# Heads 8 to 11 of a vision-transformer block on both partition halves: scores in six rounds instead of eight

**Profile.** The page is one execution under the profiler, slowest core; times in us unless marked ns, Lnnn a source line. Parts: engine busy times, 40 slices in busy tenths (PEclk is TensorE's granted clock), DMA queues, the critical chain, the costliest instruction groups (busy, mean ns, idle before and its releaser), DMA issues.

```text
span 80.4 us, 2496 instructions
## 1 busy us (share of the span) xinstructions
PE 74.0 (92%) x1021; PEld 63.9 (79%) x1021; DVE 49.2 (61%) x146; ACT 35.3 (44%) x80; POOL 14.1 (18%) x46
## 2 busy tenths in 40 slices
PE   4998999999999999999999999999999899998800
PEld 4978996898889999889877899879897698686400
DVE  4700398902789052797678548885385876999610
ACT  0069970800004904807941964268765564113100
POOL 2000017310004304000000000000033822761150
PEclk9999999999999999999999999999999999999997
DMA  1999999910030450023540003045443000000673
GB/s 11 309 412 316 300 333 323 361 39 0 0 107 13 43 50 7 9 101 32 50 116 6 8 0 106 0 41 53 44 42 37 0 8 0 0 0 4 135 174 103
DMA packets 17166, 7.42 MB, mean 92 GB/s; under 512 B 13746, under 2 KB 16292, under 8 KB 17156
## 3 DMA queue, kind: packets, MB, share of 16 engines
q1 hardware_dynamic: 16116, 4.86, 27.7%
q10 hardware_dynamic: 960, 2.26, 8.4%
q0 software_dynamic: 80, 0.15, 0.6%
HBM read 5.62 MB, written 1.65 MB: 90 GB/s over the span
## 4 chain that ended last, share of the span: by engine, by line
PE 76%; DVE 9%; DMA 6%; issue 1%; POOL 1%; ACT 1%; POOLq 1%; SPq 0%
PE ps L834 13%; PE ps L763 10%; PE ps L897 8%; PE ps L828 8%; DMA first<-first_in 6%; PE ps L868 6%; PE ps L917 6%; PE ps L881 5%; PE ps L751 5%; PE ps L912 4%; PE ps L743 4%; PE ps L817 2%; DVE stats L482 2%; PE ps L808 1%; PE ps L775 1%
## 5 line engine op out<-in xcount | busy, mean ns | idle before, releaser
L834 PE MATMUL ps<-hnT,wqk 96*128 96x256 f32 (+3 forms) x48 | 11.5, 382 | 0.0
L834 PEld LDWEIGHTS ps<-hnT,wqk 96*128 96x128 f32 (+1 forms) x48 | 8.8, 189 | 1.4 <-issue 0.3
L370 ACT ACTIVATE kdb<-ps,small 64x256 f32<-64x256 f32 x16 | 6.2, 465 | 7.9 <-PE ps L834 7.9
L763 PE MATMUL ps<-first,x_sb 128*128 128x192 f32 x48 | 8.3, 329 | 0.0
L287 POOL TENSOR_TENSOR rstd<-ve,mhalf 128x2 f32<-128x2 f32 (+1 forms) x4 | 3.0, 744 | 28.1 <-DVE ve L491 28.1
L763 PEld LDWEIGHTS ps<-first,x_sb 128*128 128x128 f32 x48 | 7.8, 196 | 0.1
L278 POOL TENSOR_TENSOR rstd<-ve,mhalf 128x2 f32<-128x2 f32 (+1 forms) x5 | 3.4, 682 | 24.8 <-DVE ve L491 24.8
L736 PE MATMUL ps<-idle 128*128 128x128 f32 x38 | 6.7, 338 | 1.0 <-DVE idle L642 1.0
L897 PE MATMUL ps<-vd,pT 102*32 102x102 f32 x256 | 7.3, 254 | 0.2 <-ACT pT L392 0.2
L736 PEld LDWEIGHTS ps<-idle 128*128 128x128 f32 x38 | 6.1, 246 | 1.6 <-DVE idle L642 1.0
L897 PEld LDWEIGHTS ps<-vd,pT 102*32 102x32 f32 x256 | 5.5, 109 | 1.7 <-issue 1.4
(11 more groups left out here) (118 smaller groups left out, 131.9 us busy)
## 6 DMA issues: line engine op xcount, KB each, us to landing
x_sb<-x_in ACTq DMA_DIRECT2D x1, 768.0 KB, 9.9
x_sb<-x_in SPq DMA_DIRECT2D x1, 768.0 KB, 11.3
v_scratch<-v_sb SPq DMA_DIRECT2D x4, 192.0 KB, 2.1
vd<-v_scratch SPq DMA_DIRECT2D x24, 32.0 KB, 2.8
out_patch<-fin SPq DMA_DIRECT2D x6, 96.0 KB, 2.3
first<-first_in ACTq DMA_DIRECT2D x1, 448.0 KB, 5.8
first<-first_in SPq DMA_DIRECT2D x1, 448.0 KB, 5.2
x_sb<-x_in SPq DMA_DIRECT2D x1, 384.0 KB, 7.1
```

Of the source, the lines that this page charges most:

```text
L370: sc.activation(patch_places(kdb[:, s, n]), by_image(qbB[64:P, 0:TOK]), ACT.Copy, scale=mask[0:64, n:n + 1])
L763: last = pe.matmul(embedB[s][:, t], patches[s][:, k, t:TOK:2], wtok[:, k], start=(k == 0), stop=(k == KC - 1))
L834: last = pe.matmul(dst[:, 0:n], wqk[0:C + c, c, col * P:(col + 1) * P], hnT[0:C + c, c, tokens(s):tokens(s) + n], start=(c == 0), stop=(c ...
```

**Starting point.**

- time, median of 3 runs: 82.63 us (82.28 to 82.83)
- the profiled execution: 82.21 us, its span 80.4 us
- granted TensorE clock: 0.993 of full speed
- TensorE matmul busy: 74.0 us, 92% of the span
- VectorE busy: 49.2 us, 61%
- ScalarE busy: 35.3 us, 44%
- share of TensorE in the chain that ended last: 76%
- ScalarE, key copies of heads 8 to 11 (L370): 16 of 465 ns
- ScalarE, exponentials (L385): 8 of 542 ns

**Reference program.**

```python
def _L0_attn_ref(x_q, w_qkv, b_qkv, w_out, b_out):
    qkv = jnp.einsum('bne,fe->bnf', x_q, w_qkv) + b_qkv          # E = 192
    qkv = qkv.reshape(b_sz, n, 3, NUM_HEADS, HEAD_DIM).transpose(0, 3, 2, 1, 4)   # 12 heads of 16
    q, k, v = (qkv[:, :, 0], qkv[:, :, 1], qkv[:, :, 2])
    q = q * SCALING
    attn = jnp.einsum('bhqd,bhkd->bhqk', q, k) + 1.0
    attn = jax.nn.softmax(attn, axis=-1)
    out = jnp.einsum('bhqk,bhkd->bhqd', attn, v)
    out = out.transpose(0, 2, 1, 3).reshape(b_sz, n, EMBED_DIM)
    return jnp.einsum('bne,fe->bnf', out, w_out) + b_out
...
h = _L0_tok_ref(x, W, b, pos_emb)                    # 64 images, 16 patches of 768 values -> 192
h = jnp.concatenate([broadcast(cls_tok), h], axis=1) # 17 tokens an image
h = h + _L0_attn_ref(_layernorm(h), ...)
h = h + _L0_ffn_ref(_layernorm(h), ...)              # a tree of 21 nodes, one path a token
```

**Modification.** The queries of heads 8 to 11 are held twice over the partitions: images of the first half of a group (t = 0) on partitions 0 to 63, those of the second half (t = 1) on 64 to 127; their keys likewise. So the projection of the last 64 channels is made apart for queries and keys and for each half of the tokens, into the output partitions of that half, and the class token's column is projected once more for the lower half. The scores of these heads take the lower rows for images 0 to 7 and the upper rows for images 8 to 15. The six rounds alternate between the row halves, and the scores lie in two banks instead of three. A half of the exponentials is made in two activations instead of one. ScalarE's copies of these heads' keys and queries go over 128 partitions and half the columns.

```diff
-        qb = sb("qb", [64, ST, QPAD])
-        kdb = sb("kdb", [64, ST, QH, SC])
+        qb = sb("qb", [P, ST, HC8 + 16])
+        kdb = sb("kdb", [P, ST, QH, HC8])
...
-        kaB, qaB, qbB = ps[:, 7], ps[:, 5], ps[:, 6]
-        scB = ps[:, 2:5, 0:SB * NT]
+        kaB, qaB = ps[:, 7], ps[:, 5]
+        kbB, qbB = ps[:, 6, 0:P + 4], ps[:, 6, 256:256 + P + 4]
+        scB = ps[:, 2:4, 0:6 * BW]
...
                 for n in range(QH):
-                    sc.activation(patch_places(kdb[:, s, n]), by_image(qbB[64:P, 0:TOK]), ACT.Copy, scale=mask[0:64, n:n + 1])
+                    sc.activation(half_places(kdb[:, s, n]), half_images(kbB[:, 0:P]), ACT.Copy, scale=mask4[:, n:n + 1])
...
-                shifted = dif[:, s % 2].rearrange("p (q g r) -> p g q r", q=Q, g=4)
-                sc.activation(ex[:, i].rearrange("p (g c) (h k) -> p g (c h k)", g=2, k=NT).rearrange("p g (q r) -> p g q r", q=Q),
-                              shifted[:, 2 * i:2 * i + 2], ACT.Exp, bias=1.0).then_inc(exp_done, 1)
+                shifted = dif[:, s % 2].rearrange("p (u b r) -> p u b r", u=2, b=6)
+                by_q = ex[:, i].rearrange("p (g c) w -> p g (c w)", c=2).rearrange("p g (q r) -> p q g r", q=Q)
+                sc.activation(by_q[:, 0:2], shifted[:, :, 2 * i:2 * i + 2], ACT.Exp, bias=1.0)
+                sc.activation(by_q[:, 2], shifted[:, i, 4:6], ACT.Exp, bias=1.0).then_inc(exp_done, 1)
...
+            def project_rest(s, dst, col):
+                W = slice(col, col + 64)
+                for c in range(2):
+                    for t in range(2):
+                        n = P if s or t == 0 else P + 1
+                        last = pe.matmul(dst[64 * t:64 * t + 64, 0:n], wqk[0:C + c, c, W],
+                                         hnT[0:C + c, c, tokens(s) + t * P:tokens(s) + t * P + n], start=(c == 0), stop=(c == 1))
+                if s == 0:
+                    for c in range(2):
+                        last = pe.matmul(dst[0:64, P:P + 4], wqk[0:C + c, c, W], hnT[0:C + c, c, CLS:CLS + 4], start=(c == 0), stop=(c == 1))
+                return last
...
                 project_tokens(s, qaB, 0)
-                project_tokens(s, qbB, 2).then_inc(pe_q, 1)
+                project_rest(s, kbB, 2 * P + 64)
+                project_rest(s, qbB, 2 * P).then_inc(pe_q, 1)
...
-                for g in range(4):
-                    for q, base, queries_at, keys_at in ((0, 0, qa, kda), (1, 64, qa, kda), (2, 0, qb, kdb)):
-                        for j in range(4):
-                            a = (4 * g + j) * NT
-                            last = pe.matmul(scB[32 * j:32 * j + 32, q, g * QH * NT:(g + 1) * QH * NT],
-                                             queries_at[base:base + 64, s, a:a + 32], keys_at[base:base + 64, s, :, a:a + NT], start=True, stop=True)
-                last.then_inc(pe_sc, 1)
+                def heads_0_to_7(g):
+                    for u in range(2):
+                        for j in range(4):
+                            a = (4 * g + j) * NT
+                            pe.matmul(scB[32 * j:32 * j + 32, u, g * BW:(g + 1) * BW],
+                                      qa[64 * u:64 * u + 64, s, a:a + 32], kda[64 * u:64 * u + 64, s, :, a:a + NT], start=True, stop=True)
+
+                def heads_8_to_11(g):
+                    for t in range(2):
+                        for j in range(4):
+                            a = (4 * g + j) * NT
+                            last = pe.matmul(scB[32 * j:32 * j + 32, t, (4 + g) * BW:(5 + g) * BW],
+                                             qb[64 * t:64 * t + 64, s, a:a + 32], kdb[64 * t:64 * t + 64, s, :, a:a + NT], start=True, stop=True)
+                    return last
+                heads_0_to_7(0)
+                heads_0_to_7(1)
+                heads_8_to_11(0)
+                heads_0_to_7(2)
+                heads_0_to_7(3)
+                heads_8_to_11(1).then_inc(pe_sc, 1)
```

More of the change, by code:

```diff
@@ L36 @@
 HB16 = SB // 2
+HC8 = HB16 * NT
+BW = QH * NT
 def vit_block(nc, first_in, x_in, posb, w_qkv, w_out_in, bvo, cls_tok, w_node, small_in, out_patch, out_cls):
@@ L92, in vit_block @@
         qa = sb("qa", [P, ST, QPAD])
-        qb = sb("qb", [64, ST, QPAD])
-        kclsb = sb("kclsb", [64, 1])
+        qb = sb("qb", [P, ST, HC8 + 16])
+        kclsb = sb("kclsb", [P, 1])
         kda = sb("kda", [P, ST, QH, SC])
-        kdb = sb("kdb", [64, ST, QH, SC])
+        kdb = sb("kdb", [P, ST, QH, HC8])
         v_sb = sb("v_sb", [P, 2, 2, 2, C])
@@ L160, in vit_block @@
         scaled, path_ready, coef_ready, fin_ready, dve_step = sem("scaled"), sem("path_ready"), sem("coef_ready"), sem("fin_ready"), sem("dve_step")
-        consts_set, pool_consts, rstd_ready, std_ready, rstd2_ready = sem("consts_set"), sem("pool_consts"), sem("rstd_ready"), sem("std_ready"), sem("rstd2_ready")
+        mask4_ready, consts_set, pool_consts, rstd_ready, std_ready, rstd2_ready = sem("mask4_ready"), sem("consts_set"), sem("pool_consts"), sem("rstd_ready"), sem("std_ready"), sem("rstd2_ready")
         kdbc_ready, vd_zero, idle_set = sem("kdbc_ready"), sem("vd_zero"), sem("idle_set")
@@ L183, in by_image, with half_places, half_images @@
             return ap.rearrange("p (t n b) -> p t b n", t=2, b=HB16)
+        def half_places(ap):
+            return ap.rearrange("p (b n) -> p b n", n=NT)[:, :, 1:]
+        def half_images(ap):
+            return ap.rearrange("p (n b) -> p b n", b=HB16)
         TREES = ((0, 4), (4, 2), (6, 3))
@@ L289, in spread_cls_key @@
             def spread_cls_key():
+                pool.wait_ge(mask4_ready, 1)
                 pool.wait_ge(kcls_copied, 1)
-                full = [64, ST, QH, SB]
+                full = [P, ST, QH, HB16]
                 pool.tensor_tensor(kdb[:].rearrange("p s h (b n) -> p s h b n", n=NT)[:, :, :, :, 0],
                                    kclsb[:].unsqueeze(2).unsqueeze(3).to_broadcast(full),
-                                   mask[0:64, 0:QH].unsqueeze(1).unsqueeze(3).to_broadcast(full), ALU.mult).then_inc(kdbc_ready, 1)
+                                   mask4[:].unsqueeze(1).unsqueeze(3).to_broadcast(full), ALU.mult).then_inc(kdbc_ready, 1)
             steps = [0]
@@ L308, in _ @@
             pool.memset(qa[:, :, SC:], 0.0).then_inc(pool_consts, 1)
-            pool.memset(qb[:, :, SC:], 0.0).then_inc(pool_consts, 1)
+            pool.memset(qb[:, :, HC8:], 0.0).then_inc(pool_consts, 1)
             pool.memset(path[:, :, 0:1], 0.0).then_inc(pool_consts, 1)
@@ L320, in _ @@
             deviation(3, 4, 2, P)
-            pool.wait_ge(in_small, 16)
             spread_cls_key()
@@ L363, in copy_cls_key @@
                 sc.wait_ge(pe_q, 1)
-                sc.wait_ge(in_small, 16)
-                sc.activation(kclsb[:], qbB[64:P, CLS:CLS + 1], ACT.Copy).then_inc(kcls_copied, 1)
+                sc.activation(kclsb[:], kbB[:, P:P + 1], ACT.Copy).then_inc(kcls_copied, 1)
             def copy_keys(s):
                 sc.wait_ge(pe_q, s + 1)
+                if s == 0:
+                    sc.wait_ge(mask4_ready, 1)
                 for n in range(QH):
-                    sc.activation(patch_places(kdb[:, s, n]), by_image(qbB[64:P, 0:TOK]), ACT.Copy, scale=mask[0:64, n:n + 1])
+                    sc.activation(half_places(kdb[:, s, n]), half_images(kbB[:, 0:P]), ACT.Copy, scale=mask4[:, n:n + 1])
             def copy_queries(s):
@@ L374, in copy_queries @@
                     sc.wait_ge(pool_consts, 5)
-                    sc.activation(cls_places(qb[:, :, 0:SC]), qbB[0:64, CLS:CLS + 1].unsqueeze(2).to_broadcast([64, ST, SB]), ACT.Copy, scale=SCALING)
+                    sc.activation(cls_places(qb[:, :, 0:HC8]), qbB[:, P:P + 1].unsqueeze(2).to_broadcast([P, ST, HB16]), ACT.Copy, scale=SCALING)
                     sc.activation(cls_places(qa[:, :, 0:SC]), qaB[:, CLS:CLS + 1].unsqueeze(2).to_broadcast([P, ST, SB]), ACT.Copy, scale=SCALING)
-                sc.activation(patch_places(qb[:, s, 0:SC]), by_image(qbB[0:64, 0:TOK]), ACT.Copy, scale=SCALING)
+                sc.activation(half_places(qb[:, s, 0:HC8]), half_images(qbB[:, 0:P]), ACT.Copy, scale=SCALING)
                 sc.activation(patch_places(qa[:, s, 0:SC]), by_image(qaB[:, 0:TOK]), ACT.Copy, scale=SCALING).then_inc(qk_copied, 1)
@@ L503, in masks @@
                 dve.wait_ge(in_small, 16)
-                dve.tensor_tensor(mask4[:], mask[:, 0:QH], mask[:, QH:HA], ALU.add)
+                dve.tensor_tensor(mask4[:], mask[:, 0:QH], mask[:, QH:HA], ALU.add).then_inc(mask4_ready, 1)
                 dve.tensor_reduce(out=halfof[:], in_=ident[0:B, 0:B].rearrange("p (x c t) -> p c x t", c=2, t=2), axis=AX.XY, op=ALU.add)
@@ L581, in row_maxima @@
                 dve.wait_ge(pe_sc, s + 1)
-                scores = scB.rearrange("p q (h k) -> p q h k", k=NT)
-                after(dve.tensor_reduce(out=smax[:].rearrange("p (q h) -> p q h", q=Q), in_=scores, axis=AX.X, op=ALU.max))
```

(6 more changed lines are left out.)

**Effect.** New time over old: 1.025, so slower.

The changed kernel took 85.11 us (median of four runs, 83.93 to 85.59) against 82.45 us before: a ratio of 1.025, 95% interval 1.019 to 1.031. In a second set it took 84.58 us against 82.38 us, ratio 1.0275 (1.021 to 1.034).

The account below looks back on a forecast made before the run. The prediction took TensorE's own work to set the end from 13 to 62 us. It summed -1.05 (fewer score rounds) + 0.5 (narrow tiles) + 0.3 (class-token matmuls) = -0.25 us, and forecast 82.4 us, range 81.4 to 83.5 us.

Parts of the forecast that it names:

- TensorE's own work sets the end there, and ScalarE's does not: From 13 to 62 us TensorE's work sets the end; ScalarE's shorter key copies and extra exponential do not move it.
- the list: The list of TensorE's waits from 13 to 62 us, which had only 0.2 us for ScalarE.
- two rounds less save 0.26 us a group, 1.05 us in all: Scores stages of 1.19 us: two rounds less save about 0.26 us each, 1.05 us for four image groups.
- The count of rounds: Scores of each image group: eight rounds, four of them on the lower half alone, become six on both halves.
- the lower half set the stage before: Scores before the change: the lower half starts a new round about every 0.13 us, 0.26 to 0.27 us a pair.
- six rounds on both halves go at the lower half's pace: Scores after the change: six rounds on both halves, still about 0.13 us a round.
- the two column halves of the narrow projections overlap: Projection of the last queries and keys: if both column halves run together, the streams again last 0.87 us a group.
- they cost 0.8 us in all, with the class token's extra matmuls: Narrow projections: 0.5 us over all groups for narrow tiles, plus 0.3 us for group 0's extra class-token matmuls.
- The prediction's own way to a slower end: Projections' column halves do not overlap: 3.5 us less the 1.05 saved, about 85.1 us; slower by over 1% had chance 0.23.
- what was put down for them: Extra class-token matmuls in the projection of group 0: 0.3 us.
- 0.13 us a group: Narrow projection matmuls start and drain badly: 0.13 us on each group, 0.5 us in all.

**Why the prediction was wrong.**

It said about no change, 82.4 us; the kernel took 85.11 us, 2.5% more (84.58 us in a second set). The main cause is the narrow projections: made alone in the kernel before, they lengthened the stretch from the bias matmuls (TensorE's work from 13.17 us on) to the second attention stage (the one right behind the scores of group 3) by 1.58 us, from 37.26 to 38.84 us. The six rounds and all the rest of the change gave back only 0.24 us (38.60 us, without gaps in TensorE's instructions). Such gaps then added 0.84 us in the second set's profile of the changed kernel and 1.40 us in the first set's.

**That TensorE's own work sets the end there, and ScalarE's does not: right for the work, but the list left out time in which TensorE stands still (below).** ScalarE's key copies fell from 465 to 368 ns and its exponentials grew from 542 to 437 + 321 ns, and neither can be found in the time: when 144 instructions were put ahead of its work, the changed kernel's TensorE matmuls had no wait for ScalarE. The profile of the changed kernel as it stands does name ScalarE's copy of the probabilities as what ended 0.6 us of TensorE's waiting before the second attention stage. The order of ScalarE's copies shows that it was not. Its timeline there:

```profile
47.87 0.63 ACT L403 ACTIVATE pT<-ps 102x512 f32<-102x512 f32 x1
...
52.45 0.58 ACT L403 ACTIVATE pT<-ps 102x512 f32<-102x512 f32 x1
```

The copy that this stage needs is the first of the two, done at 48.50 us, five microseconds before the stage began at 53.56 us. The one named serves the next group. The stage's only other wait is for VectorE's scaled logits (`hx`), done at 51.42 us.

**That two rounds less save 0.26 us a group, 1.05 us in all: wrong, the step that failed most.** A round is four images' matmuls on one half of the rows; the lower half had eight in a scores stage and the upper half four, and after the change each has six. A scores stage went from 1.19 to 1.13 us (1.22 us for group 1 in both profiles). The count of rounds was right, and nearly right was that the lower half set the stage before: without the upper half's matmuls (heads 4 to 7 left out) its eight rounds took 1.08 us, 0.135 us each. Wrong was that six rounds on both halves go at the lower half's pace. They took 1.13 us, 0.19 us each. Taking the halves in turn image by image left 1.12 us, so the order within a round is not the reason. The weight loads of the stage show where the pace falls:

```profile
45.79 0.30 PEld L892 LDWEIGHTS ps<-kda,qa 64*32 64x32 f32 x32 [0.17 <-issue]
46.00 0.35 PEld L899 LDWEIGHTS ps<-kdb,qb 64*32 64x32 f32 x15
...
46.58 0.24 PEld L899 LDWEIGHTS ps<-kdb,qb 64*32 64x32 f32 x15
```

The first 32 loads (two for each matmul, two rounds on each half) start within 0.21 us, 6.6 ns apart. The next 49 need 0.58 us, 11.8 ns apart, and with the halves in turn image by image both figures are the same. The lower half alone kept one pace, after its first set of 8 loads another every 0.12 us to the last. What slows down after a number of loads, in either order, points to how fast TensorE takes up instructions rather than to the halves: the stage has 48 matmuls before and after the change. No run tested that, so the cause stays open.

**That the two column halves of the narrow projections overlap: right; that they cost 0.8 us in all, with the class token's extra matmuls: wrong.** They took 1.03 us a group and not the 1.74 us of halves one after the other. The prediction's own way to a slower end, column halves that do not overlap, happened to give 85.1 us. That it meets the measured time is chance, as the loss did not come about that way. The class token's extra matmuls cost about what was put down for them: group 0 lost 0.70 us, group 1 0.36 us, and in the chain of the changed kernel those matmuls take 0.30 us. But the prediction charged 0.13 us a group, and to the narrow stage alone. The stage itself cost 0.16 us more, and the wide stage behind it paid as well: the values after the narrow projection of group 1 took 1.65 us instead of 1.45 us. The waits of TensorE's weight loads (us in total, times, longest) show the way in:

```profile
PEld ps L853 <- issue: 1.3, 4, 0.3
```

The loads ahead of the narrow matmuls of each of the four groups stood idle for 0.33 us with nothing to wait for in the profile. The Trainium skill (TensorEngine Tiling (Array Packing), Key Properties) says that a change of the tiling mode drains TensorE; the trace agrees, with 0.33 us without a weight load on the way in. The change puts a narrow stage between wide ones in three of the four groups; in group 3, where the narrow scores follow at once, the loss was 0.16 us.

**Not foreseen: TensorE stops at the ends of its instruction blocks.** The first attention stage broke off after 22 of 32 records, in both profiles of the changed kernel, and the second began late. Between the two gaps lie 126 matmul records (10 of attention, 8 of values, 8 of folding the output weights, 4 of transposes, 96 of scores), each with a weight load, and 4 waits that are instructions of their own: 256 instructions. The kernel before got gaps at these counts, after the same 1217 and 1473 instructions of TensorE that the trace lists, when 112 instructions were put ahead of its work; the stretch to the second attention stage became 0.65 us longer. The changed kernel lost its own gaps when 144 were put ahead. The profile's page shows the transfers:

```profile
q8 instruction: 8, 0.13, 0.7%
```

Eight packets and 0.13 MB make 16 KB each. The Trainium skill (Runtime: NRT & Kernel Launch, Instruction fetch mechanics) puts the refill at blocks of 16 KiB, 256 instructions; the trace agrees, with 256 between the gaps. In all six gaps (two in each of three profiles) TensorE went on 1.3 to 1.6 us after such a packet had landed. In the kernel before, the packets had landed 2.9 and 1.65 us before TensorE reached the same two counts, and it did not stop. The same section of the Trainium skill calls the crossing of a block's end mostly hidden. Here it was hidden before the change, and cost 0.65 to 1.40 us over two crossings where scores and attention pass a block in few microseconds; the measurement decides. The change adds 112 instructions to TensorE, which moves the ends of its blocks into such a place.

**Last, a delay of the second attention stage is handed on.** The values of groups 2 and 3 are loaded back in twelve transfers that may start only when that stage is done (group 3's only after a later one) and that SyncE issues mostly 0.67 us apart. In the changed kernel's profile this chain ran from 54.52 to 66.14 us, and the first attention stage of group 3 waited 0.5 us for it. In the second set's profile, with shorter gaps, there was no such wait.

**What to carry to other kernels.**

Before a row or column half is filled, take from the trace what a round on both halves costs, not only how often one half starts a new round; here 0.135 us became 0.19 us, with the number of matmuls unchanged. Splitting a matmul into narrow tiles was paid twice, in the narrow stage and in the wide one behind it. Where a narrow stage followed, it cost less (0.16 us against 0.36 us), so it looks worth while to put narrow stages next to each other; no run tried it. If TensorE breaks off inside a stage that waits for nothing, count instructions between the breaks: a change that only adds instructions can move the end of a block into a dense stretch, and some idle matmuls at the start show whether it did. As a remedy they gave nothing here, since they delayed the start by as much as they saved.

**What the runs showed of the hardware.**

- TensorE stands still at ends of instruction blocks where small matmuls follow each other closely: breaks 256 instructions apart, at the same two counts (1217 and 1473) in the changed kernel and in the one before with 112 instructions put ahead, and gone with 144 ahead of the changed one. It went on 1.3 to 1.6 us after a 16 KB packet of instructions had landed. From the bias matmuls to the second attention stage the changed kernel took 40.00 and 39.44 us, and 38.60 us with shifted blocks. What sets the time of a packet wasn't tried.
- Matmuls of 64 rows and 32 columns, scores stage: 1.08 us for 32 on the lower half, 1.19 us with 16 more on the upper half, 1.13 us with 24 on each, 1.12 us with the halves in turn. With 24 on each, the first 32 weight loads started 6.6 ns apart and the next 49 11.8 ns apart.
